# A cross-attention block: the order of loads and copies on SyncE's queue in the first chunk

## The diff under test

After the probability transposes of the first chunk, SyncE now waits for the last product with the context (`kv_ps`) and loads w2 piece 0 and the first x tile of the second chunk, then waits for the last value (`kv_out`) and loads w2 piece 1, then the other x tiles, each when its buffer is free, and only then makes the copies of the values. No other engine's program is changed.

```diff
@@ move_values @@
                 even, odd = slice(0, BATCH, 2), slice(1, BATCH, 2)
-                sp.wait_ge(kv_out, 2 * KT)
                 for a in range(2):
@@ slot @@
                     for t in range(TT):
                         move_probs(c, t)
                     if first:
-                        move_values()
-                        for n in W2_ORDER[2:]:
-                            load_w2(n)
+                        sp.wait_ge(kv_ps, 2 * KT)
+                        load_w2(W2_ORDER[2])
+                        load_x(0, 0)
+                        sp.wait_ge(kv_out, 2 * KT)
+                        load_w2(W2_ORDER[3])
                     if isinstance(c, int) and c == 1:
 
                         sp.wait_ge(conv_lo, len(conversions))
                     for t in range(TT):
-                        if loads:
+                        if loads and not (first and t == 0):
                             load_x(c, t)
                         if t and not first:
                             move_norm(c, TT + t - 1, hT[par], h_moved)
                     if not first:
                         move_norm(c, TT + 3, hT[par], h_moved)
+                    else:
+                        move_values()
                 if loads:
 
                     sp.wait_ge(o_ps, 4 * c + TT)
```

## The computation

```python
q = layer_norm(x); qh = q @ wq + bq          # 16 heads of 32
kh, vh = context @ wk + bk, context @ wv + bv
probs = softmax(causal(qh . kh / sqrt(32)))
x = x + (probs . vh) @ wo + bo
h = layer_norm(x)
out = x + gelu(h @ w1 + b1) @ w2 + b2        # 512 -> 2048 -> 512
```

## Baseline

| what | us |
|---|---|
| median of 3 runs | 1852.21 (1851.82 to 1852.67) |
| profiled execution, device time | 1853.13 |
| profiled execution, span | 1851.3 |
| TensorE busy with matmuls | 1798.9 (97%) |
| VectorE busy | 1244.7 (67%) |
| ScalarE busy | 644.0 (35%) |
| GpSimd busy | 445.3 (24%) |
| first of the four value copies issued (start of SyncE's entry) | 98.26 |
| the two last value copies issued | 105.30 |
| the last two w2 pieces issued | 106.59 |
| the four x rows of the second chunk issued | 108.74 |

### One profiled run, no edit

The page is one execution under the profiler, slowest core; times in us unless marked ns, Lnnn a source line. Parts: engine busy times, 40 slices in busy tenths (PEclk is TensorE's granted clock), DMA queues, the critical chain, the costliest instruction groups (busy, mean ns, idle before and its releaser), DMA issues.

```text
span 1851.3 us, 26679 instructions
## 1 busy us (share of the span) xinstructions
PE 1798.9 (97%) x10261; PEld 820.7 (44%) x10261; DVE 1244.7 (67%) x1926; ACT 644.0 (35%) x803; POOL 445.3 (24%) x378
## 2 busy tenths in 40 slices
PE   6769999999999999999999999999999999999999
PEld 3324444444444444444444444444444444444444
DVE  6876877676775768667576766757686575866622
ACT  5654433242332424233242423324242232424211
POOL 3512232031411214131231313213151221413200
PEclk8789999999999999999999999999999999999999
DMA  8240232323042232404123140322414033241200
GB/s 290 52 125 1 58 80 57 81 46 92 1 92 46 51 87 35 96 8 89 49 46 92 26 88 24 72 66 46 92 24 87 28 64 74 46 92 24 46 23 23
DMA packets 287931, 116.55 MB, mean 63 GB/s; under 512 B 262552, under 2 KB 264384, under 8 KB 287808
## 3 DMA queue, kind: packets, MB, share of 16 engines
q1 hardware_dynamic: 287808, 114.87, 27.8%
HBM read 31.22 MB, written 16.78 MB: 26 GB/s over the span
## 4 chain that ended last, share of the span: by engine, by line
PE 91%; DVE 5%; DMA 2%; ACT 1%; POOL 1%; issue 1%; SPq 1%; DVEq 0%; ACTq 0%
PE ff_ps L1190 35%; PE ff_ps L1456 34%; PE at_ps L1190 17%; PE at_ps L1349 3%; PE at_ps L1389 1%; DVE w_all L874 1%; ACT arena L664 1%; DMA w_all<-in_L_xattn_w 0%; DMA arena<-in_L_xattn_wk 0%; DVE arena L1110 0%; PE ff_ps L1262 0%; POOL arena L585 0%; DVE arena L874 0%; DVE smax L1108 0%; DVE arena L1163 0%
## 5 line engine op out<-in xcount | busy, mean ns | idle before, releaser
L1190 PE MATMUL ff_ps<-arena,w_all 128*128 128x512 f16 x3072 | 702.8, 381 | 7.2 <-DVE w_all L874 3.2
L1456 PE MATMUL ff_ps<-w_all,arena 128*128 128x512 f16 x3072 | 699.5, 380 | 3.2 <-DVE w_all L874 3.2
L1190 PEld LDWEIGHTS ff_ps<-arena,w_all 128*128 128x128 f16 x3072 | 300.2, 98 | 377.3 <-issue 18.6
L1456 PEld LDWEIGHTS ff_ps<-w_all,arena 128*128 128x128 f16 x3072 | 294.7, 98 | 361.7 <-issue 11.4
L797 ACT ACTIVATE arena<-ff_ps,b1p,scales 128x512 f32<-128x512 f32 x256 | 198.7, 776 | 624.7 <-PE ff_ps L1190 621.9
L1163 DVE TENSOR_SCALAR arena<-arena,scales 128x512 f16<-128x512 f32 x256 | 150.3, 587 | 205.8 <-ACT arena L797 205.7
L874 DVE SCALAR_TENSOR_TENSOR arena<-arena,scales 128x512 f16<-128x512 f32 x256 | 239.3, 935 | 9.1
L535 POOL TENSOR_TENSOR rstd<-ve,minus_half 128x1 f32<-128x1 f32 x128 | 85.8, 670 | 563.4 <-DVE ve L846 563.4
L580 POOL TENSOR_TENSOR x_sb<-x_sb,bo_row 128x512 f32<-128x512 f32 x64 | 92.6, 1478 | 361.5 <-PE at_ps L1349 361.5
L729 ACT ACTIVATE norm_hl<-xhat 128x512 f16<-128x512 f32 x120 | 74.0, 628 | 286.0 <-DVE xhat L863 286.0
L585 POOL TENSOR_TENSOR arena<-arena,rsum 128x1024 f32<-128x1024 f32 x64 | 124.8, 1970 | 179.6 <-DVE rsum L1136 179.6
(11 more groups left out here) (162 smaller groups left out, 1364.1 us busy)
## 6 DMA issues: line engine op xcount, KB each, us to landing
x_sb<-in_x SPq DMA_DIRECT2D x64, 256.0 KB, 2.8
out_x<-arena SPq DMA_DIRECT2D x64, 256.0 KB, 2.1
w_all<-in_L_xattn_w SPq DMA_DIRECT2D x6, 1024.0 KB, 11.7
arena<-in_L_xattn_w SPq DMA_DIRECT2D x2, 1024.0 KB, 15.6
v_sb<-v_sb SPq DMA_DIRECT2D x6, 256.0 KB, 3.7
arena<-in_ctx SPq DMA_DIRECT2D x1, 1024.0 KB, 5.8
arena<-in_L_xattn_wk SPq DMA_DIRECT2D x1, 1024.0 KB, 8.0
arena<-in_L_xattn_wq SPq DMA_DIRECT2D x1, 1024.0 KB, 7.8
```

The costliest lines, as they stand in the source:

```text
L1190: last = nc.tensor.matmul(out_ap, s, m, start=(i == 0), stop=(i == n - 1))
L1456: last = nc.tensor.matmul(ff2_ps[:, t, :], pair[:, s, rows], m[:, j], start=(j == 0 and i == 0), stop=(j == NJ - 1 and i == 2))
```

## Forecast, written ahead of the run

TensorE limits the steady chunks, so only time in the start, before about 140 us, moves the end: 1852.21 - 4.04 (wait) - 0.3 (part of slack) + 0.3 (shared DMA engines), about 1848.2 us, range 1846.3 to 1850.6.

## On the chip

The kernel needs nearly the same time, 0.24% less.

| kernel | median us | runs | ratio to before (95% interval) |
|---|---|---|---|
| before | 1853.3 | 20 | 1 |
| changed | 1848.69 | 20 | 0.9976 (0.9969 to 0.9984) |

The account below looks back on a forecast made before the run.

Parts of the forecast that it names:

- The main cause: After TensorE's first up-projection group: its 4.04 us wait for the second w2 sum goes whole, as both sums end earlier.
- The landing of the pieces: On SyncE's loads: w2 pieces leave at about 87 and 99 us, take 8.74 us each; the second lands near 108 us.
- The x rows: At VectorE's 6.89 us wait: x rows land by about 109 us, and their statistics fill idle time instead of delaying it.
- The shared DMA engines: At the probability transposes sent at 82 to 86 us: the first w2 piece shares their DMA engines, costing 0.3 us.
- the strongest way to slower: The 1 MB piece delays the transposes by 8.74 us; TensorE loses about 7 us, giving 1855 to 1856 us; slower: chance 0.05.
- The slack behind: In VectorE's chain of scales and conversions after the wait: its own slack adds some 0.5 us gain, 0.3 us counted.

## Afterwards

### Why the prediction was right

I forecast 1848.2 us (1846.3 to 1850.6) for the changed kernel, a gain of 4.0 us on the 1852.21 us of three runs, and it took 1848.69. The kernel before took 1853.3 us in 20 runs, 1.1 us more than I had started from, and the gain was 4.6 us by the medians; the level was off by 0.5 us because these two deviations, 1.1 and 0.6 us, partly cancel. Each step of the forecast is given in bold before it is judged.

**The main cause (TensorE's wait for the sum of the last w2 piece goes whole).** It held, but the wait was only one of two ways in which the late sum cost time. In the kernel before, SyncE held that piece behind six copies of the values and the wait for four of them; it left with its neighbour at 106.59 us, could be summed at 116.15, and TensorE stood 4.04 us until 118.21. ScalarE's activation of the first up-projection group stands behind the same sum, and VectorE waited for that in turn, ahead of its reading of the maxima that give w2 its scale. Now the piece leaves at 97.82 us, there is no wait, and ScalarE begins the sum 4.95 us earlier, counted from the start of that group. In seven of the eight kernels traced the maxima were read 7.4 to 8.0 us after this sum began. With the w2 pieces moved alone the kernel took 1850.08 us against 1853.04, ratio 0.9985, and gained 2.97 of the 3.95 us between the first up-projection group and the end. With the x rows moved alone, and the pieces left last, it took 1855.89 us: the transposition of the sums came 3.59 us later than before, and the end 3.49 us later.

**The landing of the pieces (8.74 us each, the second near 108 us).** The second landed 5.3 us after its issue, at about 103 us; the 8.74 us had been measured with two pieces and the x rows under way together. Nothing hung on it: ScalarE came to the sums at 108.67 us, close to the forecast (109.2 us, less the 0.45 us by which this execution was ahead). Even with both pieces sent together behind the last value the time from that group to the end was the same (1737.18 against 1737.26 us). The early first piece is thus of no use here.

**The x rows (their statistics fill idle time of VectorE).** The direction was right, the share was not priced. VectorE works in program order, and these statistics stand ahead of its reading of the maxima. In the changed kernel they did fill idle time, from 109.41 us on. With the pieces ahead but the x rows behind the copies the maxima were read 2.2 us later than in the changed kernel, and 1.0 us of the end went. I had written that the x rows' wait "gates nothing earlier than the same stretch"; within that stretch it can come last, and I gave that no term.

**The shared DMA engines (a loss of 0.3 us at the probability transposes).** There was none. TensorE's product that waits for them began 10.44 us after the last two of them were sent, in both kernels (81.92 to 92.36 us before, 81.48 to 91.92 after), and they landed 4.4 us after their issue in both (median). So the strongest way to slower, a transpose held up by the piece's whole time, didn't occur, though the piece left at 86.10 us, right behind the transposes.

**The slack behind (some 0.5 us, of which I counted 0.3).** This is the term that was mis-sized, twice and with opposite signs. The maxima were read 5.17 us earlier, 1.1 more than the wait: without the gap TensorE's second group ran in 2.75 us instead of 5.07, so TensorE was no longer the last, and VectorE, which now was, had come 4.95 us forward with the sum. Then 1.2 us of it were given back: the fifth group started 5.19 us early and took 5.30 us instead of 4.45, and the gain was 3.95 us at the end. The windows by 4 us show the granted clock of the changed kernel (length, busy us of each engine, PEclk, DMA share, GB/s):

```profile
114.00:118.00 4.00, 4.00 (x21) 1.80 (x19) 3.26 (x9) 1.61 (x3) 0.55 (x1) 1.00 0.21 47
...
134.00:138.00 4.00, 3.88 (x10) 1.37 (x11) 0.06 (x1) 0.00 (x0) 0.00 (x0) 0.50 0.02 4
```

and of the kernel before:

```profile
118.00:122.00 4.00, 3.79 (x10) 1.43 (x11) 3.33 (x10) 2.21 (x4) 1.10 (x2) 0.50 0.02 6
...
138.00:142.00 4.00, 2.24 (x7) 0.84 (x8) 1.70 (x3) 0.00 (x0) 0.00 (x0) 0.76 0.02 4
```

The clock (0.50 is the 1.2 GHz level, 1.00 the 2.4 GHz one) is high in the second group where TensorE came without a gap (114 to 118 us), low there after the wait of 4.04 us (118 to 122 in the kernel before), and low in the fifth group behind later waits (134 to 138). How much of a group runs at the low level isn't a matter of the last wait's length alone: with waits of 4.59 and 3.39 us the fifth group took 5.30 us, with waits of 5.90 and 2.68 us, in the kernel with the w2 pieces moved alone, 4.45. What decides between these two I can't say from the runs. Two runs separate what the clock gave from what it took. With 16 extra matmuls in the wait of the kernel before, its second group also took 2.75 us, but the end didn't move (ratio 0.9995, 0.9986 to 1.0005): the clock is not the source of the gain. With 20 extra matmuls in each of the changed kernel's next two waits the fifth group took 2.76 us, and the end came 2.91 us earlier: the clock is what took part of it back. That the 4.0 us came out so close, against 3.95 us from the first group to the end, was luck in part: the two errors, +1.1 and -1.2 us, nearly cancel.

The Trainium skill, "TensorE: Matmul & The Clock Gate", section "Part 1: The HAM clock gate", says that these two levels are the only ones and that activity releases the lower one. The trace agrees as far as it shows: twelve equal matmuls took 2.75 us in one state and 5.02 to 5.33 us in the other.

### What to carry to other kernels

On a queue that issues in program order, look at what each wait holds back behind it, and order the entries by when their data is needed; copies whose first reader is two chunks away don't belong ahead of a load that ends a wait. Move together what the consumers need together: the loads of the sums and the x rows had the same customer a step later, and only both gave the whole 4 us. Follow every consumer of a late result, not only the engine with the longest wait: in the kernel before TensorE's path to the maxima ended at 123.75 us and VectorE's at 123.65, so speeding up TensorE's alone gave nothing. Count a wait of TensorE as more than its length only after looking at who comes last behind it, and at what the clock does in the next wait.

### What the runs showed of the hardware

In these runs a load's time to landing went with what was ahead of it on SyncE's queue: 1 MB of w2 took 5.3 us with nothing under way ahead of it, and 10.60 us behind four copies within SBUF of 256 KB each. The last of the four copies in turn took 4.93 us to land in the kernel before, and 8.34 us with the 1 MB load ahead of them. In stretches of such copies alone the queue moved 205 to 216 GB/s, and 366 to 426 GB/s in those of the loads, with the DMA engines busy for nine tenths or more in both. The DMA view of the changed kernel, 97 to 112 us in 40 slices (busy tenths, then GB/s):

```profile
DMA  0000590299999999991033899999999999961000
GB/s 0 0 0 0 16 66 0 82 415 404 399 426 388 371 426 404 393 366 38 0 109 137 322 344 281 232 208 213 213 205 216 213 205 213 197 139 49 22 0 0
```

The Trainium skill, "DMA: Bandwidth & Descriptors", section "Queues, rings and completion order", says that descriptors of one queue are consumed in ring order on each DMA engine. The trace of the load behind the copies agrees in the main: SyncE's wait for the four copies ended 3.7 us after the load was issued (107.64 to 111.34 us), and with the 5.3 us of the load by itself that makes 9.0 of the 10.60 us. The other 1.6 us, with the two last copies sent behind it in the meantime, no run explains.

Matmuls whose product is thrown away, put into two waits, made the kernel 2.91 us shorter from the first group to the end, with no other engine's work changed: 40 extra matmuls of 512 columns, 8.96 us of TensorE's time, for a fifth group of 2.76 us instead of 5.30. With 16 of them in the earlier wait of the kernel before, the next group was as fast, and nothing was saved.
